# Quarter-wise waits in the last retention tile, and the first search round split into an early count and a late one

### What is the reference?

```python
x = x + ga * _L0_attn_ref(h, ...)            # retention, feed-forward and layer norm
h = _layernorm(x, axis=-1) * (1 + cb) + sb
# in _L0_ffn_ref, with x = h: 16 experts, capacity 1024 tokens each
rms = jnp.sqrt(jnp.mean(xf * xf, axis=-1, keepdims=True) + EPS)
xn = xf / rms * norm_weight
logits = xn @ router_weight.T + router_bias
_, idx = jax.lax.top_k(logits.T, top_k)      # each expert takes its 1024 tokens with the highest logits
```

### What does the change do?

In every tile VectorE centres the four chunks before it waits for the root, and signals h2 and xn chunk by chunk; ScalarE takes the squares as each h2 chunk is done. In the last tile alone TensorE transposes each xn chunk as it comes, into two banks at once; ScalarE copies the first bank and VectorE the second; SyncE issues two of the four transfers of logits and ScalarE the other two.

The constants of the search (and the load that they need) move into the retention stage. Before the meeting VectorE counts the table's first 1536 columns against 0, and TensorE transposes those columns. After it VectorE counts the last 512 columns, TensorE adds both counts for round 1 and then transposes the last four pieces. Round 1 is no longer followed by extra matmuls (keep_clock).

```diff
+def send_logits(K, t, e, i, g):
+
+    q, column = P // t.C, i % K.PER_ROW * t.GT + g * P
+    e.dma_start(K.logits[i // K.PER_ROW::K.G, column:column + P],
+                t.lg[i % 2][g * q:g * q + K.E, :]).then_inc(K.sem(f"lg_sent{i % 2}"), 16)
+
+
+def all_but_last_logits(K, t, e):
+
+    for parity in range(2):
+        e.wait_ge(K.sem(f"lg_sent{parity}"), 16 * t.C * (t.N // 2 - parity))
...
         elif name == "route":
             e.wait_ge(s("lg"), i + 1)
-            for g in range(t.C):
-                column = i % K.PER_ROW * t.GT + g * P
-                e.dma_start(K.logits[i // K.PER_ROW::K.G, column:column + P],
-                            t.lg[i % 2][g * q:g * q + K.E, :]).then_inc(s(f"lg_sent{i % 2}"), 16)
+            for g in range(t.C if i < t.N - 1 else t.C // 2):
+                send_logits(K, t, e, i, g)
...
@@ -602,10 +617,10 @@
                     e.wait_ge(s("v_part"), m - SLICES + 1)
                 e.copy(t.gT.high[:, g % SLICES, :], K.banks[t.bank["expand", i, g, 0]][:, :]).then_inc(s("gT_high"), 1)
         elif name == "squares":
-            e.wait_ge(s("h2"), i + 1)
             if i >= 2:
                 e.wait_ge(s("var_rms"), i - 1)
             for c in range(C):
+                e.wait_ge(s("h2"), C * i + c + 1)
                 if i or c:
                     e.wait_ge(s("sumsq"), C * i + c)
                 e.activation(t.square[:, :], t.h2[i % 2][:, c, :], ACT.Square, scale=D ** -0.5,
@@ -613,7 +628,7 @@
         elif name == "turn_out":
             if i >= 1:
                 e.wait_ge(s("lg_product"), i)
-            for k in range(KD):
+            for k in range(KD if i < t.N - 1 else 1):
                 e.wait_ge(s("xn_turned"), 2 * i + k + 1)
                 e.copy(t.xnT[:, k * 2:k * 2 + 2, :].rearrange("p a d -> p (a d)"), K.banks[t.bank["turn_out", i, k]][:, :]).then_inc(s("xnT"), 1)
         elif name == "route":
...
@@ -621,6 +636,10 @@
             if i >= 2:
                 e.wait_ge(s(f"lg_sent{i % 2}"), 16 * C * (i // 2))
             e.activation(t.lg[i % 2][:, :], K.banks[t.bank["route", i, 0]][:, 0:P], ACT.Identity, bias=t.router_bias[:, 0:1]).then_inc(s("lg"), 1)
+            if i == t.N - 1:
+                e.wait_ge(s("lg"), i + 1)
+                for g in range(C // 2, C):
+                    send_logits(K, t, e, i, g)
...
@@ -736,15 +755,14 @@
             v.wait_ge(s("x1"), i + 1)
             moments(v, step, c, t.stats, t.moments["x1"], t.var["x1"][:, :], lambda n: x1[:, n, :], C, 1e-5, s("var_x1"))
         elif name == "modulate_out":
+            for n in range(C):
+                v.scalar_tensor_tensor(out=t.h2[i % 2][:, n, :], in0=t.x1[i % 2][:, n, :], scalar=t.moments["x1"][:, n, 0:1], in1=row[:, 2, :],
+                                       op0=ALU.subtract, op1=ALU.mult).then_inc(step, c.up())
+            v.wait_ge(step, c.n)
             v.wait_ge(s("root_x1"), i + 1)
             for n in range(C):
-                m = v.scalar_tensor_tensor(out=t.h2[i % 2][:, n, :], in0=t.x1[i % 2][:, n, :], scalar=t.moments["x1"][:, n, 0:1], in1=row[:, 2, :],
-                                           op0=ALU.subtract, op1=ALU.mult).then_inc(step, c.up())
-            v.wait_ge(step, c.n)
-            for n in range(C):
-                m = v.scalar_tensor_tensor(out=t.h2[i % 2][:, n, :], in0=t.h2[i % 2][:, n, :], scalar=t.root["x1"][:, n:n + 1], in1=row[:, 3, :],
-                                           op0=ALU.mult, op1=ALU.add)
-            m.then_inc(s("h2"), 1)
+                v.scalar_tensor_tensor(out=t.h2[i % 2][:, n, :], in0=t.h2[i % 2][:, n, :], scalar=t.root["x1"][:, n:n + 1], in1=row[:, 3, :],
+                                       op0=ALU.mult, op1=ALU.add).then_inc(s("h2"), 1)
         elif name == "rms":
             v.wait_ge(s("sumsq"), C * (i + 1))
             v.tensor_scalar(t.var["rms"][:, :], t.sumsq[i % 2][:, :], 1e-5, None, ALU.add).then_inc(s("var_rms"), 1)
@@ -754,13 +772,36 @@
                 v.wait_ge(s("xn_turned"), 2 * (i - 1))
                 v.wait_ge(s(f"xn_sent{i % 2}"), 16 * (i // 2))
             for n in range(C):
-                m = v.scalar_tensor_tensor(out=t.xn[i % 2][:, n, :], in0=t.h2[i % 2][:, n, :], scalar=t.root["rms"][:, n:n + 1],
-                                           in1=t.nw_row[:, :], op0=ALU.mult, op1=ALU.mult)
-            m.then_inc(s("xn"), 1)
+                v.scalar_tensor_tensor(out=t.xn[i % 2][:, n, :], in0=t.h2[i % 2][:, n, :], scalar=t.root["rms"][:, n:n + 1],
+                                       in1=t.nw_row[:, :], op0=ALU.mult, op1=ALU.mult).then_inc(s("xn"), 1)
+        elif name == "turn_out" and i == t.N - 1:
+            v.wait_ge(s("xn_turned"), 2 * i + 2)
+            v.wait_ge(s("lg_product"), i)
+            v.tensor_copy(t.xnT[:, 2:4, :].rearrange("p a d -> p (a d)"), K.banks[t.bank["turn_out", i, 1]][:, :]).then_inc(s("xnT"), 1)
+    round_constants(K, v, c)
+    all_but_last_logits(K, t, v)
+    v.wait_ge(s("xn"), C * t.N)
+    marks = t.h2[0][:, :, :].rearrange("p c d -> p (c d)").bitcast(BF16)
+    with K.nc.allow_low_precision("a whole number up to 2048"):
+        v.tensor_scalar(marks[:, 0:K.W - GT], K.logits[:, 0:K.W - GT], K.zero[:, 0:1], None, ALU.is_ge, ALU.add,
+                        accum_out=K.early[:, 0:1]).then_inc(s("vector_setup"), 1)
+
+
+def round_constants(K, v, c):
+
+    v.tensor_reduce(K.first_row[:, :], K.ident[:, ::K.G], AX_X, ALU.add).then_inc(K.dve_step, c.up())
+    v.wait_ge(K.sem("ones_in"), 16)
+    v.tensor_scalar(K.of_count[:, :], K.block_ones[:, :], STRONG, None, ALU.mult)
+    for both in (K.need, K.count, K.early):
+        v.tensor_copy(both[:, 1:2], K.zero[:, :])
+    v.wait_ge(K.dve_step, c.n)
+    below = (K.W - K.EXACT) * K.G / 2 - K.CAP
+    v.tensor_scalar(K.need[:, 0:1], K.first_row[:, :], 0.75, below / K.G, ALU.mult, ALU.add)
+    v.tensor_scalar(K.of_signs[:, :], K.block_ones[:, :], -0.5 * STRONG, None, ALU.mult).then_inc(K.sem("vector_setup"), 1)
 
 
 def retention_tensor(K, t, t0, pe):
-    s, D, C, KD, KF = K.sem, K.D, t.C, K.KD, K.KF
+    s, D, C, KD, KF, GT = K.sem, K.D, t.C, K.KD, K.KF, t.GT
 
     def take(bank, signal, value):
         K.free.take(pe, bank, s(signal), value)
...
@@ -841,10 +882,19 @@
                     m = pe.matmul(out, x, w, start=False, stop=f == KF - 1 and j == 2 and c % 2 == 1)
             m.then_inc(s("v_part"), 1)
         elif name == "turn_out":
-            pe.wait_ge(s("xn"), i + 1)
-            for k in range(KD):
-                bank = take(t.bank["turn_out", i, k], "xnT", 2 * i + k + 1)
-                turn_columns(pe, bank, C, lambda n: t.xn[i % 2][:, n, k * P:(k + 1) * P], K.ident, s("xn_turned"))
+            if i < t.N - 1:
+                pe.wait_ge(s("xn"), C * (i + 1))
+                for k in range(KD):
+                    bank = take(t.bank["turn_out", i, k], "xnT", 2 * i + k + 1)
+                    turn_columns(pe, bank, C, lambda n: t.xn[i % 2][:, n, k * P:(k + 1) * P], K.ident, s("xn_turned"))
+            else:
+                pair = [take(t.bank["turn_out", i, k], "xnT", 2 * i + 2) for k in range(KD)]
+                for n in range(C):
+                    pe.wait_ge(s("xn"), C * i + n + 1)
+                    for k in range(KD):
+                        m = pe.transpose(pair[k][:, n * P:(n + 1) * P], t.xn[i % 2][:, n, k * P:(k + 1) * P], K.ident[:, :])
+                        if n == C - 1:
+                            m.then_inc(s("xn_turned"), 1)
         elif name == "route":
 
             pe.wait_ge(s("xnT"), 2 * i + 2)
@@ -855,6 +905,14 @@
                     m = pe.matmul(bank[g * q:(g + 1) * q, 0:P], t.w_router[:, k, :],
                                   t.xnT[:, 2 * k + g // 2, (g % 2) * P:(g % 2 + 1) * P], start=k == 0, stop=k == KD - 1)
             m.then_inc(s("lg_product"), 1)
+    all_but_last_logits(K, t, pe)
+    for n in range(K.W // GT - 1):
+        turn_logits(K, pe, take(4 + n, "lg", t.N), n)
+
+
+def turn_logits(K, pe, bank, n):
+
+    turn_columns(pe, bank, PER_BANK, lambda c: K.logits[:, (n * PER_BANK + c) * P:(n * PER_BANK + c + 1) * P], K.ident, K.sem("tensor_setup"))
...
@@ -1235,7 +1291,7 @@
 
 
     def counted(n, meanwhile):
-        width = t.EXACT if n > 1 else W
+        width = t.EXACT
         v.wait_ge(*K.setup("vector", f"trial{n}"))
         with K.nc.allow_low_precision("a whole number up to 2048"):
             v.tensor_scalar(t.hits[:, 0:width], t.L[:, 0:width], t.trial[n % 2][:, :].bitcast(F32), None, ALU.is_ge, ALU.add,
@@ -1244,20 +1300,12 @@
         besides(n)
         v.wait_ge(*K.setup("tensor", f"counted_all{n}"))
 
-    def round_weights():
-        v.tensor_reduce(t.first_row[:, :], K.ident[:, ::G], AX_X, ALU.add).then_inc(step, c.up())
-        v.wait_ge(s("ones_in"), 16)
-        v.tensor_scalar(t.of_count[:, :], t.block_ones[:, :], STRONG, None, ALU.mult)
-        v.wait_ge(step, c.n)
-        below = (W - t.EXACT) * G / 2 - K.CAP
```

(65 more changed lines are left out.)

### What does the profiler show before the change?

How to read it: one execution, slowest core, us unless ns; L and a number is a source line. 1 busy time by engine, 2 the same in 40 slices (tenths; PEclk the granted TensorE clock), 3 DMA queues, 4 the chain that set the end, 5 groups by cost and what they waited for, 6 DMA issues and landing times.

```text
span 3489.0 us, 67464 instructions
## 1 busy us (share of the span) xinstructions
PE 3309.7 (95%) x25168; PEld 2788.8 (80%) x25168; DVE 2647.2 (76%) x6171; ACT 2074.5 (59%) x4055; POOL 1257.8 (36%) x1072
## 2 busy tenths in 40 slices
PE   6999999999996999999999369999999999999999
PEld 4888888888885789999999347888888888888888
DVE  5888888888877865555554378888888888888884
ACT  4667776777665555555665245555555555555554
POOL 1333333332331266656655332332333323223320
PEclk8999999999998999999999689999999999999999
DMA  5322332222212354444443365666656566666651
GB/s 179 101 94 94 114 107 99 71 80 80 74 35 89 74 121 105 94 106 107 106 96 61 91 122 121 128 124 128 126 120 123 125 128 129 124 128 127 129 102 41
DMA packets 746020, 366.38 MB, mean 105 GB/s; under 512 B 551278, under 2 KB 696246, under 8 KB 745558
## 3 DMA queue, kind: packets, MB, share of 16 engines
q1 hardware_dynamic: 717278, 319.57, 37.1%
q0 software_dynamic: 28416, 42.49, 6.7%
HBM read 224.93 MB, written 135.99 MB: 103 GB/s over the span
## 4 chain that ended last, share of the span: by engine, by line
PE 80%; DVE 9%; ACT 3%; issue 2%; DMA 2%; POOL 2%; SPq 1%; POOLq 0%; another core or an unknown queue 0%; ACTq 0%; DVEq 0%
PE bank L1594 10%; PE bank L1580 10%; PE bank L2201 10%; PE bank L2215 10%; PE bank L841 9%; PE bank L821 9%; PE bank L2172 6%; PE bank L130 5%; PE bank L2151 3%; PE bank L2183 2%; PE bank L798 2%; DVE x L723 2%; DVE stats L634 1%; PE bank L2146 1%; ACT sides L1124 1%
## 5 line engine op out<-in xcount | busy, mean ns | idle before, releaser
L1476 DVE TENSOR_TENSOR hidden_low<-bank,hidden_high 128x512 fp32r<-128x512 f32 x256 | 176.0, 688 | 243.7 <-ACT hidden_high L1177 157.8
L841 PE MATMUL bank<-w_high,gT_low 128*128 128x256 f32 x1024 | 314.7, 307 | 1.9 <-DVE gT_low L713 1.8
L1170 ACT ACTIVATE bank<-bank,fc_bias 128x512 f32<-128x512 f32 x256 | 169.7, 663 | 245.1 <-PE bank L1580 231.3
L597 ACT ACTIVATE bank<-bank,b 128x512 f32<-128x512 f32 x256 | 168.6, 659 | 242.5 <-PE bank L821 239.4
L1962 ACT ACTIVATE bank<-bank,l_b 128x512 f32<-128x512 f32 x256 | 168.9, 660 | 241.0 <-PE bank L2201 240.5
L2215 PE MATMUL bank<-l_w_high,l_hidden_low 128*128 128x256 f32 x1024 | 302.9, 296 | 0.0
L2172 PE MATMUL bank<-bandT,window 128*32 128x96 f32 x5632 | 270.6, 344 | 27.8 <-DMA bandT<-bands 22.5
L841 PE MATMUL bank<-w_low,gT_high 128*128 128x256 f32 x1024 | 289.6, 283 | 0.0
L841 PE MATMUL bank<-w_high,gT_high 128*128 128x256 f32 x1024 | 289.5, 283 | 0.0
L2215 PE MATMUL bank<-l_w_high,l_hidden_high 128*128 128x256 f32 x1024 | 285.7, 279 | 0.0
L2215 PE MATMUL bank<-l_w_low,l_hidden_high 128*128 128x256 f32 x1024 | 285.7, 279 | 0.0
(11 more groups left out here) (365 smaller groups left out, 10737.8 us busy)
## 6 DMA issues: line engine op xcount, KB each, us to landing
bandT<-bands SPq DMA_DIRECT2D x352, 240.0 KB, 3.6
fc_full<-in_L_ffn_fc_wT SPq DMA_DIRECT2D x32, 1024.0 KB
bands<-zeros SPq DMA_DIRECT2D x22, 768.0 KB, 7.5
x<-in_L_attn_x SPq DMA_DIRECT2D x32, 512.0 KB, 6.0
moe_output<-zeros SPq DMA_DIRECT2D x32, 512.0 KB, 6.3
x_after_retention<-x SPq DMA_DIRECT2D x32, 512.0 KB, 3.0
moe_input_and_gates<-xn SPq DMA_DIRECT2D x32, 512.0 KB, 4.6
x<-x_after_retention SPq DMA_DIRECT2D x32, 512.0 KB, 5.8
```

The costliest lines, as they stand in the source:

```text
L841: m = pe.matmul(out, x, w, start=False, stop=f == KF - 1 and j == 2 and c % 2 == 1)
L1170: e.activation(bank[:, :], bank[:, :], ACT.Gelu, bias=t.b1[:, x, f:f + 1]).then_inc(s("hidden_full"), 1)
L1476: v.tensor_tensor(t.hidden.low[:, n % SLICES, :], K.banks[t.bank["expand", i, f, 0]][:, :], t.hidden.high[:, n % SLICES, :], ALU.subtract) ...
```

### How long did it take before?

| | |
|---|---|
| profiled execution | 3490.79 us, span 3489.0 us |
| PE busy | 3309.7 us, 95% |
| DVE busy | 2647.2 us, 76% |
| ACT busy | 2074.5 us, 59% |
| POOL busy | 1257.8 us, 36% |
| PE busy, 1050 to 1060, 1060 to 1070, 1070 to 1080 us | 10.00, 6.21, 0.00 us |
| PE busy, 1080 to 1090, 1090 to 1100 us | 3.05, 8.51 us |
| granted TensorE clock in these five stretches | 1.00, 1.00, 0.53, 0.50, 0.78 |

### What happened to the run time?

Change in run time: -0.34%.

The changed kernel took 3479.62 us (median of 8 runs, 3477.53 to 3483.97), the kernel before 3492.2 us in the same comparison (8 runs). The ratio is 0.9966 with a 95% interval of 0.9955 to 0.9976: 11.9 us faster, 8.4 to 15.7 us. The forecast was 3483.7 us, with 3481.3 as its lower end.

A forecast was written before the change was run, and what follows sets the result against it. TensorE was taken to bound the kernel nearly everywhere, but a chain of small steps where the change acts; 1.1 + 1.25 + 1.4 + 1.2 - 0.2 + 2.5 = 7.25 us turns 3490.9 into 3483.7 us, range 3481.3 to 3487.3.

The forecast's parts named there:

- Ahead of the meeting: Last tile, up to the meeting of all engines: savings of 1.1, 1.25, 1.4 and 1.2 us, less 0.2 us.
- Early centring and chunk-wise squares: Last tile: scaling starts about 1.1 us earlier, and squares start after one scaled quarter, not four, saving 1.25 us.
- only the last chunk's two transposes: Last tile, after the last normalized row: only a quarter's two transposes (0.5 us) left, where transposes had taken 1.97 us.
- Transposes and copies together: Last tile: remaining transposes plus copies on two engines at once shrink from 2.6 to about 1.2 us, saving 1.4.
- The transfers from two queues: Before the meeting: two issues of logits on each of two queues, not four on one (2.39 us), save about 1.2 us.
- a slower transfer from ScalarE: Before the meeting: a slower first transfer issued by ScalarE, given as an example of a more likely small loss; no size.
- The early transposes: Twelve transposes (2.8 us) should just fit into the wait for the logits' transfers; 0.2 us taken back for them.
- Behind the meeting: Search round 1: first decision comes after about 1.3 us, not 3.75, saving 2.5 us.
- The 512-column count: Behind the meeting: count of about 0.8 us that, with a product of 0.4 us, precedes the first decision.
- a clock that rises later: In the search: TensorE's clock rises later and, with new waits and signals, eats the gain and more, ending at 3493 us.
- The expert stage: Behind the search: not among the forecast's terms, which cover only the chain up to the end of search round 1.
- The rival of the forecast: Every tile: new waits and signals cost about 0.15 us in each of 32; with the clock, 3493 us; slower: 0.04.

### Why the prediction missed

The kernel became 11.9 us faster (8.4 to 15.7), where 7.25 us were forecast. The gain inside the region that was looked at, up to the end of the search, came out smaller than forecast (6.67 - 1.35 = 5.3 us); the excess lies in the expert stage, for which the forecast counted nothing.

**The main cause.** Between the last statistics of x1 and the first decision of the search, 6.67 us went: 4.02 ahead of the meeting of the engines (17.89 to 13.87) and 2.65 behind it (3.77 to 1.12). A kernel with the retention's end changed alone reached the meeting 4.16 us sooner and ran at a ratio of 0.9984 (0.9975 to 0.9993); one with the search's split alone had the 2.65 us and ran at 0.9986 (0.9977 to 0.9995). These two ratios are not the price of the two steps alone: in their profiles 1.9 and 2.3 us of the gain lie at the start of the expert stage, and in the second 1.8 us more come from the moved tiles. The 6.67 us are the change's own work, and the larger part of the gain.

**Ahead of the meeting: 4.75 us forecast, 4.02 measured.** Early centring and chunk-wise squares were forecast at 2.35 us; the squares began 2.36 us sooner, of which 2.17 were left at xn, as they came 0.60 us apart and not 0.54. The step that failed here was that only the last chunk's two transposes (0.5 us) would be left when xn was done. TensorE had stood idle for 11.65 us and was granted half the clock (1.2 GHz; 0.50 from 1079 to 1082 us); the eight transposes took 1.94 us and the four chunks of xn 1.67, so TensorE gained nothing on VectorE; the first transpose began 0.63 us after xn, and all eight had ended 0.9 us after the last chunk. Transposes and copies together gave 1.0 us in place of 1.4. The transfers from two queues gave 1.0 us in place of 1.2: issuing took 1.13 and 1.39 us side by side, where one queue took 2.39, but ScalarE's second transfer landed 1.95 us after its start, SyncE's last had taken 1.76 (a slower transfer from ScalarE was named in the forecast as a likely small loss). The Trainium skill (DMA: Bandwidth & Descriptors, Issuing engines are not separate DMA queues) says that issuing from several engines saves only the sequencer's time; by that rule the gain here is the time of two issues, an estimate of half of 2.39 us, and the trace agrees with its 1.0 us. The early transposes took back 0.14 us, where 0.2 was forecast: with them the meeting was reached after 13.87 us, without them after 13.73.

**Behind the meeting: 2.5 us forecast, 2.65 measured.** The 512-column count took 0.75 us (0.8 forecast), and the product that adds it to the early count 0.28 us (0.4 forecast).

**The clock: left out of the sum, 1.35 us lost.** The forecast named a clock that rises later as a risk; what came was a clock that was full at the meeting and fell again. Without the extra matmuls of round 1 TensorE was busy for 1.30 of the 3 us behind the meeting; the granted clock then fell to half at 1090.3 us for 3.4 us, and round 2's extra matmuls took 2.77 us (1.54 at full clock) and held up round 3. The search took 69.50 us in place of 68.15. With those matmuls put back it took 68.36, with the clock granted full from 1087 to 1094 us. The Trainium skill (TensorE: Matmul & The Clock Gate, What's actually happening) calls the low clock the default that activity releases; this pair of kernels agrees at this place.

**The expert stage: forecast at nothing, 4.0 us.** The forecast took the rest of the kernel as unchanged, and this is the step that put the time outside the range: without these 4.0 us the measured 3479.62 us would be 3483.6, where 3483.7 were forecast. That this fits so well is luck, as the part that the forecast looked at gave 5.3 us and not 7.25, and some 2.5 us of the 11.9 are not placed at all. The expert stage has two parts.

- *1.8 us by addresses.* The change makes seven small tiles one level further out, and with that the experts' weights and hidden tiles lie 32 bytes further. Over 25 steps of the stage TensorE needs 565.4 us in place of 567.15; the same 3674 matmuls stand in both, and the step behind the last 512-column product takes 228.1 ns in place of 237.5, 192 times. The kernel before with these seven tiles moved and nothing else needs 565.4; with 32 unused bytes and nothing else, 564.8. Retention's end alone, with the old addresses, keeps 567.15.
- *2.3 us at the stage's start.* From the search's end to the first of those steps it takes 112.64 us, before 114.91. In the profile of before, the clock fell to half around the wait for the first gathered rows, for two spells of 3.4 us, and four extra matmuls took 1.92 us in place of 0.97. The four kernels with half clock on their first transposes of gathered rows (before, its two variants with other addresses, and the change with the extra matmuls of round 1 put back) took 114.3 to 114.9 us; the four others took 112.6 to 113.0, among them one with retention's end as before. The spell is worth 1.7 to 2.0 us of the 2.3, and the addresses about 0.3: with the spell it is 114.91 at the old addresses and 114.3 to 114.7 at others, without it 112.98 at the old ones and 112.6 to 112.8 at others. What makes the spell come or stay away was not isolated: each kernel was profiled once, and the timing of its search differs. So it is not shown that this part comes from the change in every execution.

Together 6.67 - 1.35 + 1.76 + 2.27 = 9.35 us. Two variants of the changed kernel timed in one comparison, one with 32 unused bytes and one with the extra matmuls put back, stand at 0.9974 (0.9964 to 0.9983) and 0.9973 (0.9962 to 0.9984), 9.1 and 9.4 us; 11.9 us, with 8.4 as its lower end, is in keeping with that. What may be left beyond 9.35 us is not explained.

The rival of the forecast, that small waits and signals in all tiles cost 0.15 us each, is ruled out: from the 33rd to the 249th transpose of xh the retention stage took 851.60 us before and 851.15 after, and 851.2 to 851.6 in the six other profiles.

### What carries over to other kernels?

Take a chain at a meeting of engines apart step by step: each wait for a whole tile that a part would satisfy was worth what the rows of the kernel before said, within 0.4 us. For chunk-wise work behind an idle TensorE, take the durations from rows at half clock, as the transposes here had it (0.50 granted). And when tiles are made elsewhere, compare the pace of stages that were not touched before crediting the gain to the idea: here 32 bytes were worth 1.8 us.

### What did the runs show of the hardware?

- The pace of fp32 products that fill TensorE depends on where the operands lie: from the 33rd to the 241st transpose of gathered rows 615.2 us passed at one placement, 612.6 to 613.3 at three others, with the same instructions in the stage. The matmul behind the last 512-column product started after 237.5 ns there and after 228.1 to 231.6 elsewhere (means of 192). A multiple of 64 bytes isn't the rule, as one of the fast placements is none.
- A low spell of the clock that is avoided in one place can come back in another: extra matmuls in round 1 shortened the search by 1.14 us, and in the same profile a spell of 6.8 us stood at the experts' start, and the way to the first of the 26 products was 1.7 us longer.
